# A transformer's last FFN as one loop with its norm, and a residual moved from VectorE to GpSimd

### What does this kernel compute?

```python
x = x + _L0_xattn_ref(_layernorm(x), ..., ctx_2048, ctx_2048, 54)   # memory attention: keys and values are the context
x = x + _L0_ffn_ref(_layernorm(x), ...)                              # 2 of 8 experts, DFF 1024
x = x + _L1_xattn_ref(_layernorm(x), ctx_2048, mask, ...)            # 16 heads, int8 rounding
x = x + _L1_ffn_ref(_layernorm(x), L1_ffn_w_gating, L1_ffn_w_linear)
...
def _layernorm(x, axis=-1, eps=1e-05):
    m = jnp.mean(x, axis=axis, keepdims=True)
    v = jnp.var(x, axis=axis, keepdims=True)
    return (x - m) / jnp.sqrt(v + eps)
...
def _L0_xattn_ref(x, W_qkv, W_o, ...):
    ...
    scores = coef * jnp.einsum('bsd,bnd->bsn', Q, K_mem)
    scores = scores - jnp.max(scores, axis=-1, keepdims=True)
    thr = jax.lax.top_k(scores, clip_k)[0][..., -1:]
    scores = jnp.where(scores < thr, -jnp.inf, scores)
    att = jax.nn.softmax(scores, axis=-1)
    out = jnp.einsum('bsn,bnd->bsd', att, V_mem)
    return out @ W_o.T
...
def _L1_ffn_ref(x, w_gating, w_linear):
    ...
    def _qdot(x, w, out_dtype=BF16):
        return jnp.dot(x.astype(E4M3), w.astype(E4M3), preferred_element_type=out_dtype)
    ff_gate = _qdot(x, w_gating[0])
    gate_value = jax.nn.gelu(ff_gate)
    ff1 = _qdot(x, w_gating[1])
    activations = gate_value * ff1
    outputs = _qdot(activations, w_linear)
    return outputs
```

### What does the change do?

In memory attention TensorE's product with the output weights moves from the end of a turn into the turning of the context one turn later. ScalarE copies it to SBUF, and GpSimd scales it and adds it to x; VectorE keeps the reciprocal, now behind the 48 short maxima of the next batch. In the experts' stage the last FFN's raw weights are loaded, cast by VectorE and stored to DRAM as bf16. In head attention a fourth step of the residual takes the statistics of each batch's finished rows. The last FFN is one block: x comes group by group behind the cast weights, VectorE scales and casts the rows of a group two groups ahead, GpSimd casts them and the activations back to bf16 and adds the results to x, VectorE takes every second copy of the second up product, and the down products stand between the up products of the next group.

```diff
         def _(pool):
             def copy_queries(i, u):
                 pool.tensor_copy(qb[u][:], t["QT"][:, :, bass.ds((i * 2 + u) * S, S)]).then_inc(qb_full, 1)
+            def residual(b, u):
+                pool.wait_ge(y_done, b + 2)
+                stand_alone(pool, g.passed)
+                pool.wait_ge(rinv_done, b + 1)
+                stand_alone(pool, g.passed)
+                pool.tensor_scalar(yb[u][:], yb[u][:], rinv[u][:, 0:1], None, ALU.mult).then_inc(added, 1)
+                pool.wait_ge(added, b * 2 + 1)
+                pool.tensor_tensor(t["X"][:, b, :], yb[u][:], t["X"][:, b, :], ALU.add).then_inc(added, 1)
+
             for u in range(2):
                 copy_queries(0, u)
-            with pool.Fori(1, PAIRS) as i:
+            for u in range(2):
+                pool.wait_ge(s_full, u + 1)
+                copy_queries(1, u)
+            with pool.Fori(2, PAIRS) as i:
                 for u in range(2):
                     pool.wait_ge(s_full, i * 2 + u - 1)
                     copy_queries(i, u)
+                    residual(i * 2 + u - 4, u)
+            for b in range(B - 4, B):
+                residual(b, b % 2)
         @block.tensor
         def _(pe):
@@ -466,10 +482,12 @@
...
-            def turn_context(b, i, u):
+            def turn_context(b, i, u, finish=None):
                 pe.wait_ge(c_in[u], (i + 1) * 32)
                 for n in range(TT):
                     r = n % 2
+                    if finish is not None and n == 1:
+                        project(finish)
...
-                pe.wait_ge(y_done, b + 1)
                 for k in range(KC):
                     for j in range(CHUNKS):
                         last = pe.matmul(ov[:, k * P:k * P + S], C[u][0:WIDTH[j], j, k * P:(k + 1) * P], attT[0:WIDTH[j], j, :],
                                          start=(j == 0), stop=(j == CHUNKS - 1))
                 last.then_inc(pv_full, 1)
+
+            def project(b):
                 pe.wait_ge(oT_ready, b + 1)
+                pe.wait_ge(y_done, b + 1)
                 for k in range(KC):
                     last = pe.matmul(y, oT[:, k, :], t["o0T"][:, k, :], start=(k == 0), stop=(k == KC - 1))
                 last.then_inc(y_full, 1)
-            def turn(b, i, u):
-
-                turn_context(b + 1, i + (u + 2) // CS, (u + 2) % CS)
+            def turn(b, i, u, first=False):
+
+                turn_context(b + 1, i + (u + 2) // CS, (u + 2) % CS, None if first else b - 2)
                 turn_weights(b - 1, u)
...
+            def copy_y(b, u, again=True):
+                act.wait_ge(y_full, b + 1)
+                if again:
+                    stand_alone(act, g.passed)
+                    act.wait_ge(added, b * 2 - 2)
+                act.activation(yb[u][:], y, ACT.Copy).then_inc(y_done, 1)
+
             for r in range(2):
                 act.sem_inc(tr_free[r], 1)
             act.sem_inc(at_free, 2)
             act.sem_inc(att_ready, 2)
-            def turn(b, i, u):
+            def turn(b, i, u, again=True):
                 copy_context(b + 1)
+                if again is not None:
+                    copy_y(b - 2, u, again)
                 copy_weights(b - 1, 1 - u)
                 exps(b, u)
@@ -602,21 +636,26 @@
             exps(0, 0)
...
-            def choose(b, u, between=None):
+            def invert(b, u, again=True):
+
+                if again is None:
+                    return
+                dve.wait_ge(att_ready, b + 3)
+                stand_alone(dve, g.passed)
+                if again:
+                    dve.wait_ge(added, b * 2 - 2)
+                dve.reciprocal(rinv[u][:], esum[u][:]).then_inc(rinv_done, 1)
+
+            def choose(b, u, again=True):
                 ch.loop(b, 0, LINKS)
@@ -641,14 +690,13 @@
                 for n in range(CUTS):
                     dve.max(cand[:, n, :], sc[u][:, cuts[n]:cuts[n + 1]]).then_inc(cand_done, 1)
+                invert(b - 1, 1 - u, again)
                 dve.wait_ge(cand_done, b * CUTS + CUTS)
                 stand_alone(dve, g.passed)
                 ch.link(dve.tensor_reduce(eighth[:], cand[:, :, 7], AX.X, ALU.max))
                 row = cand[:].rearrange("s n e -> s (n e)")
                 search(row, row, negate_max)
                 dve.tensor_tensor(short[:], eighth[:], top[:, CLIP_K - 1:CLIP_K], ALU.is_gt).then_inc(short_ready, 1)
-                if between:
-                    between()
                 dve.wait_ge(short_full, b + 1)
                 ch.link(dve.tensor_copy(count[:], short_sum))
                 rows = dve.value_load(count[:].bitcast(U32), min_val=0, max_val=2 ** 31 - 1)
@@ -661,23 +709,17 @@
                 dve.wait_ge(exp_done, b + 1)
                 dve.scalar_tensor_tensor(out=att[:], in0=sc[u][:], scalar=top[:, CLIP_K - 1:CLIP_K], in1=att[:],
-                                         op0=ALU.is_ge, op1=ALU.mult, accum_out=esum[:]).then_inc(att_ready, 1)
-                dve.wait_ge(att_ready, b + 3)
-                ch.link(dve.reciprocal(rinv[u][:], esum[:]))
-
-            def residual(b, u):
-                dve.wait_ge(y_full, b + 1)
-                dve.scalar_tensor_tensor(out=t["X"][:, b, :], in0=y, scalar=rinv[u][:, 0:1], in1=t["X"][:, b, :],
-                                         op0=ALU.mult, op1=ALU.add).then_inc(y_done, 1)
+                                         op0=ALU.is_ge, op1=ALU.mult, accum_out=esum[u][:]).then_inc(att_ready, 1)
             dve.sem_inc(y_done, 1)
-            choose(0, 0)
-            choose(1, 1, lambda: residual(0, 0))
-            with dve.Fori(1, PAIRS) as i:
+            choose(0, 0, None)
+            choose(1, 1, False)
+            choose(2, 0, False)
+            choose(3, 1)
+            with dve.Fori(2, PAIRS) as i:
...
+            sp.dma_start(fraw[:, 2, :].rearrange("p (c k) -> p c k", c=FC), rows_of(w["L1_ffn_w_linear"], FC)).then_inc(fw_in, 16)
+            for n in range(2):
+                sp.dma_start(fraw[:, n, :].rearrange("p (c k) -> p c k", c=KC), rows_of(w["L1_ffn_w_gating"][n])).then_inc(fw_in, 16)
             store_first()
             for j in range(GROUP - 1):
                 store_stack(j, j % 2)
             store_group(1)
+            sp.wait_ge(fw_cast, 4)
+            sp.dma_start(ff_dram, fb[:]).then_inc(x_out, 16)
             with sp.Fori(2, GROUPS) as gi:
...
+            def cast_weights(a, z, n):
+                dve.wait_ge(fw_in, 48)
+                dve.tensor_scalar(f8[:, a:z, :], fraw[:, a:z, :], F8_MAX, -F8_MAX, ALU.min, ALU.max, saturate=False).then_inc(fw_cast, 1)
+                dve.wait_ge(fw_cast, n)
+                dve.tensor_copy(fb[:, a:z, :], f8[:, a:z, :]).then_inc(fw_cast, 1)
+
             dve.sem_inc(tmp_ready, 5)
             dve.sem_inc(x_done, 2)
             results(0)
+            cast_weights(2, 3, 1)
             queries(1, False)
+            cast_weights(0, 2, 3)
             results(1)
             with dve.Fori(2, GROUPS) as gi:
...
-            WEIGH, MSTEPS, RSTEPS = 9, 5, 3
+            WEIGH, MSTEPS, RSTEPS = 9, 5, 4
...
+                elif step == 3:
+                    dve.wait_ge(x_done, b + 1)
+                    stand_alone(dve, g.passed)
+                    dve.bn_stats(t["stats"][:, b, :], xo[u][:])
...
+def last_ffn(g, t, ff_dram, x_dram, out):
     nc = g.nc
+    X = g.sb("X_last", [S, B, D])
...
+    DOWN_AT, TURN_AT, SCALE_AT, CAST_AT = (2, 4, 5, 7), 3, (1, 2, 3, 4), 5
+    def weights(part, c, f):
+        o = c * DFF + f * P
+        return W[:, part, o:o + P]
     with nc.Block() as block:
         @block.sync
         def _(sp):
+            def load(gi):
+                sp.dma_start(X[:, gi * GROUP:(gi + 1) * GROUP, :],
+                             x_dram[gi * GROUP:(gi + 1) * GROUP].rearrange("b s d -> s b d")).then_inc(x_in, 16)
+            load(0)
+            sp.dma_start(W[:], ff_dram).then_inc(w_in, 16)
+            for gi in range(1, GROUPS):
+                sp.wait_ge(x_in, gi * 16)
+                load(gi)
+            for gi in range(GROUPS):
+                sp.wait_ge(x_done, (gi + 1) * GROUP + 2)
+                sp.dma_start(out[gi * GROUP:(gi + 1) * GROUP].rearrange("b s d -> s b d"),
+                             X[:, gi * GROUP:(gi + 1) * GROUP, :]).then_inc(stored, 16)
+            sp.wait_ge(stored, GROUPS * 16)
+        @block.tensor
+        def _(pe):
+            def turn(gi):
+                u = gi % 2
+                pe.wait_ge(xb_done, gi + 1)
+                if gi >= 2:
+                    pe.wait_ge(xt_done, gi - 1)
+                for k in range(KC):
+                    for j in range(GROUP):
+                        c = k * BANK + j * S
+                        last = pe.transpose(tr[u][:, c:c + S], xb[u][:, j, k * P:(k + 1) * P], t["identb"][0:S, 0:S])
+                last.then_inc(tr_full, 1)
+            def up_product(gi, f):
+                n = gi * FC + f
+                if f == 0:
+                    pe.wait_ge(xt_done, gi + 1)
```

(220 more changed lines are left out.)

125 lines of the change are left out of this document (7 added, 118 removed).

### What did one profiled run look like?

One profiled execution on the slowest core, in us unless ns is written; L12 is line 12 of the kernel. 1 busy time (PEld: TensorE's weight loads), 2 busy tenths in 40 slices (PEclk: granted clock), 3 DMA queues, 4 the chain that ended last, 5 costly groups with the idle time before them and its releaser, 6 DMA issues. The chain is left out here.

```text
span 3362.8 us, 79612 instructions
## 1 busy us (share of the span) xinstructions
PE 2946.6 (88%) x29357; PEld 1970.2 (59%) x29357; DVE 2004.2 (60%) x5803; ACT 1660.3 (49%) x2587; POOL 581.0 (17%) x650
## 2 busy tenths in 40 slices
PE   4789969884999996899999999999999999999537
PEld 3466646663666664466666666666666666666314
DVE  3577787773245355555656565656565656566376
ACT  2344434441334342355555555555555555555447
POOL 0000000000000001432323232323232323231000
PEclk7899989985999997999999999999999999999869
DMA  2554434421001002645453535353535353534201
GB/s 61 194 192 179 174 142 189 171 106 53 9 28 31 27 28 74 146 98 133 98 135 98 135 96 136 96 137 95 138 94 138 92 140 92 140 92 106 76 14 35
DMA packets 116608, 354.73 MB, mean 105 GB/s; under 512 B 11917, under 2 KB 43545, under 8 KB 108185
## 3 DMA queue, kind: packets, MB, share of 16 engines
q1 hardware_dynamic: 116376, 351.20, 37.2%
HBM read 142.22 MB, written 66.98 MB: 62 GB/s over the span
## 5 line engine op out<-in xcount | busy, mean ns | idle before, releaser
L1579 DVE TENSOR_REDUCE block_max<-front 100x1 f32<-100x512 f32 (+1 forms) x1536 | 958.4, 653 | 694.4 <-PE front L1349 690.4
L1507 ACT ACTIVATE probs<-hs 128x800 f32<-128x800 f32 (+1 forms) x768 | 619.9, 837 | 100.4 <-PE hs L1385 98.5
L1349 PE MATMUL front<-k_stack,hq_stack 96*100 96x512 bf16 (+1 forms) x1536 | 511.7, 377 | 19.7 <-DVE block_max L1579 13.5
L1385 PEld LDWEIGHTS hs<-hq_stack,k_stack 99*128 99x128 bf16 x6144 | 356.0, 98 | 104.7 <-ACT probs L1507 12.5
L1556 POOL TENSOR_TENSOR k_rest<-k_rest,k_parts 128x512 f32<-128x512 f32 (+1 forms) x192 | 211.5, 1101 | 1172.4 <-ACT k_parts L1488 1171.5
L1385 PE MATMUL hs<-hq_stack,k_stack 99*128 99x100 bf16 x6144 | 404.3, 207 | 3.3 <-ACT probs L1507 2.1
L1337 PE MATMUL front<-wvT,hctxT 128*128 128x256 f32 x1536 | 382.1, 392 | 5.1 <-ACT k_rest L1486 3.7
L1332 PE MATMUL front<-hctxT,wkT 128*128 128x512 f32 (+1 forms) x768 | 357.0, 589 | 20.3 <-DMA hctxT<-context_turned 16.2
L1401 PE MATMUL hacc<-probs,values 128*17 128x100 f32 x12288 | 345.9, 251 | 6.2 <-ACT probs L1507 5.6
L1401 PEld LDWEIGHTS hacc<-probs,values 128*17 128x17 f32 x12288 | 247.1, 97 | 164.7 <-issue 136.3
L1492 ACT ACTIVATE values<-front 128x512 f32<-128x512 f32 x192 | 114.5, 597 | 461.1 <-PE front L1337 461.1
(11 more groups left out here) (267 smaller groups left out, 3245.4 us busy)
## 6 DMA issues: line engine op xcount, KB each, us to landing
k_stack<-k_parts SPq DMA_DIRECT2D x384, 361.0 KB, 7.0
context_turned<-ctxT SPq DMA_DIRECT2D x32, 1444.0 KB, 5.5
hctxT<-context_turned SPq DMA_DIRECT2D x32, 1444.0 KB, 11.2
ctx<-in_ctx_dram SPq DMA_DIRECT2D x32, 1408.0 KB
mask<-in_mask_BxSxS_ff_dram SPq DMA_DIRECT2D x32, 564.1 KB
q_stacks<-q_stackT SPq DMA_DIRECT2D x32, 300.0 KB, 2.6
hq_stack<-q_stacks SPq DMA_DIRECT2D x64, 150.0 KB, 2.2
W<-in_L_ffn_w_dram SPq DMA_DIRECT2D x4, 1024.0 KB
```

Of the source, the lines that this page charges most:

```text
L1349: last = pe.matmul(r[0:S, 0:m], QS[u][0:STACK, h, :], KS[u][0:STACK, h, c:c + m], start=True, stop=not masked)
L1385: last = pe.matmul(dst, KSF[u][:, c:c + P], QS[u][:, f * HH + h, :], start=True, stop=not masked)
L1507: act.activation(pr[v % PRS][0:WIDTH[j], :, :], sc[v % 2][0:WIDTH[j], :, 0:HQ * S], ACT.Exp).then_inc(e_done, 1)
L1579: dve.tensor_reduce(bmax[:, h, n:n + 1], r[0:S, 0:BLOCKS[n][1]], AX.X, ALU.max).then_inc(free[i % RING], 1)
```

### How fast was the old version?

| what | value |
|---|---|
| time, median of 3 runs | 3365.07 us |
| the profiled execution's own time | 3364.57 us |
| its span in the profile | 3362.8 us |
| mean granted TensorE clock | 0.942 |
| TensorE busy | 2946.6 us (88%) |
| VectorE busy | 2004.2 us (60%) |
| ScalarE busy | 1660.3 us (49%) |
| GpSimd busy | 581.0 us (17%) |

### What happened to the run time?

Faster: a run takes 3.5% less time than it did.

The changed kernel took 3247.54 us (median of 4 runs, 3242.62 to 3249.34) against 3364.6 us before: 117.1 us less, a ratio of 0.9651 with a 95% interval of 0.9634 to 0.9667. In the profiled executions the span went from 3362.8 to 3240.8 us.

| stage | before, us | after, us | difference |
|---|---|---|---|
| start to the experts' first product | 841.38 | 797.97 | -43.4 |
| from there to the end of the heads' last output | 2322.85 | 2322.05 | -0.8 |
| from there to the last FFN's first product | 83.3 | 12.1 | -71.3 |
| from there to the end of the span | 115.2 | 108.7 | -6.5 |

The account below looks back on a forecast made before the run. Bounds: serial work before the last FFN, ScalarE's pace in its loop, VectorE's search in memory attention, TensorE in the heads. Sum: 3365 - 68 - 8 - 14 + 3 = 3278 us, between 3258 and 3299.

Parts of the forecast that it names:

- the 68 us: Between heads' end and last FFN's first product: casts, statistics and norm leave the path, saving about 68 us of 83.3.
- 15 us ahead of the first product: Start of the last FFN: loading 2 MB takes about 11 us; with latency, short chain and table load 15 us.
- The last loop: Last FFN's loop and its end: 107 us instead of 115, 8 us less, engines near 10 to 11 us a group.
- ScalarE's losing half of its copies: Last FFN's loop: pace-setting ScalarE loses half of the "ffup" copies (32.4 us for all) but gains eight turned groups.
- the step that failed: Memory attention, VectorE's search as path: residual and waits for TensorE and reciprocal go, about 0.45 us a turn, 14 us less.
- The 3 us given back: Experts' and heads' stages: 7 us of casts on VectorE and 32 statistics under half a microsecond cost 3 us together.
- the 0.7 us estimated: Last FFN's loop: GpSimd's casts take near 0.7 us each, judged by its 0.36 us for 200 columns.

### Why was the prediction right in its direction and 30 us too small in its gain?

**The main cause of the 117 us** is the work that stood between the heads' end and the last FFN's first product: 83.3 us before, 12.1 us after, so 71.3 us. The forecast took 68 us from it, and this step was right in size: it left 15 us ahead of the first product where 12.1 were left. In the end not the loads but the preparation of the first group came last, ScalarE's copy of it ending 0.1 us before the product. The forecast had not split the 68 us. Measured by one part at a time: with only the weight casts and the statistics moved to earlier stages the kernel took 3339.68 us, and the first product came 24.2 us sooner; with everything changed but x loaded in one transfer it took 3264.65 us, and the first product came 20.8 us later than with x group by group; what is left, 26.3 us, is the norm done inside the loop: 21.7 us of norm and turns that no longer stand ahead of it, and 4.6 us because the norm no longer waits for the weights.

**The last loop** was forecast at 107 us with its end, 8 us less; it took 108.7 against 115.2. The size was right. One reason for it wasn't: the gain was partly ascribed to ScalarE's losing half of its copies. With all those copies given back to ScalarE the kernel took 3245.72 us, the same as the changed one. Two sides are in balance there. In the changed kernel VectorE set the pace of 12.2 us a group, busy for 57.13 of 60 us against ScalarE's 52.64: its clip to fp8 took 585 ns on the mean where it had taken 369, now that GpSimd's casts run beside it. With all the copies on ScalarE, that engine was busy for 58.62 of 60 us and the pace was 12.0 us.

**Memory attention is the step that failed.** The forecast allowed 0.45 us a turn and 14 us for the stage: one wait of 0.33 us behind the reciprocal, and the residual with its wait for TensorE. That term was too small by its own rows: they show 0.48 us for the residual, 0.51 for its wait and 0.33 behind the reciprocal, 1.3 us in this turn, and no reason was given for leaving 0.45 of it. The median turn became 1.22 us shorter (19.16 to 17.94), the stage 43.4 us in the two profiled executions, and with memory attention alone changed the kernel took 3325.33 us, 38.6 us less. It also weighed the parts wrongly. The reciprocal alone, moved from the end of VectorE's turn to behind the next turn's 48 short maxima with the residual left on VectorE, gave 33.5 us (3330.46 us). The changed kernel with only the reciprocal put back took 3283.42 us and lost 36 us. Moving the residual to GpSimd and the output product into the next turn is worth little beside it: 38.6 less 33.5 is 5 us, within what the two intervals leave open; by the traces the 31 turns took 593.6 us with the reciprocal alone moved and 583.1 us with the stage as changed, and 617.8 us with all but the reciprocal, against 624.1 us before. So they are worth 6 to 11 us by the traces. The residual's 0.48 us had been cheap, since VectorE would else have waited for the count: from its flag to the copy of the count it is 0.56 us with the residual in between and 0.44 us without.

Three things stood behind the small reciprocal of 0.16 us. First, the price was read off one idle column of one turn: it said 0.33 us, the next turn's said 0.71. From the accumulator's read to the first maximum it was 0.53 and 0.91 us in alternate turns, 0.7 on the mean, and nothing once nothing was waited for there. Over the 31 turns, from the start of that read, it was 24.5 of the 30.5 us that moving the reciprocal took off them. Second, the wait at the very end of an iteration put the queue's own work, the loop's branch among it, into the open in every second turn; that it is the branch is inferred from the alternation, since the loop holds two turns. On this the Trainium skill's page "Perfetto Trace Analysis" (section "DVE / Act Engine Instruction") says that the sequencer is ready for the next instruction once it has pushed one into the wait queue; the trace agrees, as with no wait behind it the maxima start at the accumulator's read. Third, and smaller, the longer turn of VectorE left TensorE waiting for its flag, 1.58 us in the turn looked at; the granted clock fell from 1.00 to 0.61 in the stretch behind it, 24 transposes took 5.47 us where they took 3.83 at the full clock (310.02 to 313.85 with the reciprocal moved), and VectorE then waited 1.28 us for TensorE in its turn. With the reciprocal moved the mean clock in that stretch of the stage is 1.00 instead of 0.94. The page "TensorE: Matmul & The Clock Gate" of the Trainium skill (section "What's actually happening") holds that throttled is the default and activity lifts it; the trace agrees, with a clock of 0.61 behind the idle time. The clock alone was not isolated, but its share is bounded: VectorE's waits for TensorE's product went from 10.9 to 6.8 us over the 31 turns, so 4 us at most come by this way. Where the reciprocal was put back in the changed kernel, VectorE's waits for TensorE stayed at 18.4 us and 29.5 of the 34.5 us that the turns grew by were the gap.

**The 3 us given back** by casts in the experts' stage and statistics in the heads did not show: from the experts' first product to the heads' end it was 2322.85 us before and 2322.05 us after. Nor did it show with only the weight casts and the statistics moved (2322.43 us). VectorE waited for TensorE in both stages; that the 32 statistics of 0.42 us and the casts fell into those waits is inferred from this.

### What carries over to other kernels?

Price a wait at the end of an engine's turn by the whole gap between the last useful operation and the next one, over several turns, and not by the small operation that stands in it; then ask whether the other engine's idle time, and a clock that falls behind it, is waited for by anyone: here that was a small part. A result that nobody needs yet, as a row sum's reciprocal, belongs behind the next batch of independent work. What stands ahead of a loop is best split by what it waits for: loads, preparation and order of arrival each gave 20 to 26 us here, and each needed its own edit. The rows of an engine whose operations overlap are added up by the distance of their starts and not by their durations.

### What did the runs show of the hardware?

- GpSimd and VectorE stretch each other: GpSimd's cast of 128x400 took 0.59 us at 3172.31, and 1.19 us at 3168.46 beside VectorE's cast of x. VectorE's clip of 128x400 took 0.35 us alone and 1.18 us beside GpSimd's cast, from the changed kernel's timeline:

```profile
3169.60 1.04 POOL L1904 CAST xb_d<-x_d 100x1024 bf16<-100x1024 fp8e4 x1
3169.68 1.18 DVE L1964 TENSOR_SCALAR ffact<-ffact 128x400 fp8e4<-128x400 bf16 x1
...
3175.64 0.35 DVE L1964 TENSOR_SCALAR ffact<-ffact 128x400 fp8e4<-128x400 bf16 x1
```

  The clip ends 0.22 us behind the cast's end. The Trainium skill's page "SBUF — State Buffer" (section "SBUF: two separate sides") describes a port pair shared by the two that is held for a whole instruction while the other blocks; this row agrees with that.
- ScalarE's rows can grow longer without the engine becoming slower: the same copy of 128x400 took 502 ns on the mean in the changed kernel and 592 ns with all the copies on ScalarE, the gelu 538 and 632 ns, but back to back the next operation started 0.38 to 0.39 us behind the copy and 0.43 us behind the gelu in both. The longer durations are overlap with the operations behind them.
- GpSimd casts 128x400 from fp8 to bf16 in 734 ns on the mean, near the 0.7 us estimated, and scaling a 100x256 row block costs it 0.93 us and adding it 0.73 us, against the 0.48 us in which VectorE had scaled and added.
